# Stencil row product in two fp32r passes, with its operands split by ScalarE and VectorE

**Profile.** How to read it: one execution, slowest core, us unless ns; L and a number is a source line. 1 busy time by engine, 2 the same in 40 slices (tenths; PEclk the granted TensorE clock), 3 DMA queues, 4 the chain that set the end, 5 groups by cost and what they waited for, 6 DMA issues and landing times.

```text
span 399.8 us, 9006 instructions
## 1 busy us (share of the span) xinstructions
PE 370.1 (93%) x2342; PEld 324.8 (81%) x2343; DVE 334.5 (84%) x752; ACT 247.4 (62%) x601; POOL 132.8 (33%) x224
## 2 busy tenths in 40 slices
PE   7898995999999899999999999999999999987871
PEld 5886875989898798989898988888898989876750
DVE  1369999999769999999995999999995977987474
ACT  1545291757649494949495585858592855646552
POOL 0101161314325261616160434343330613443441
PEclk9898998999999999999999999999999999999997
DMA  7996890919139492939492585859490943212413
GB/s 216 334 375 230 272 331 7 322 30 324 27 98 273 142 271 81 294 97 293 104 291 71 193 208 184 216 173 228 169 232 0 297 104 61 56 33 54 88 28 105
DMA packets 31694, 69.07 MB, mean 173 GB/s; under 512 B 9266, under 2 KB 11826, under 8 KB 27570
## 3 DMA queue, kind: packets, MB, share of 16 engines
q1 hardware_dynamic: 24178, 55.39, 39.8%
q0 software_dynamic: 6768, 12.32, 18.6%
q10 hardware_dynamic: 720, 1.00, 0.7%
HBM read 64.48 MB, written 4.19 MB: 172 GB/s over the span
## 4 chain that ended last, share of the span: by engine, by line
PE 44%; DVE 22%; issue 13%; ACT 5%; POOL 2%; DMA 1%; DVEq 1%; ACTq 0%; SPq 0%; POOLq 0%
PE o_ps L1055 12%; PE h_ps L1027 11%; PE l2o_ps L1027 6%; PE l2h_ps L1027 4%; DVE wi_lo L863 3%; PE l2h_ps L1105 3%; DVE r L778 2%; PE pair_ps L1069 2%; PE l_ps L1165 2%; DVE stats L784 2%; PE l_ps L1166 2%; DVE f L829 1%; ACT r L549 1%; PE pair_ps L1142 1%; DMA p_plus<-edges 1%
## 5 line engine op out<-in xcount | busy, mean ns | idle before, releaser
L1055 PE MATMUL o_ps<-wo_sb,hT 128*128 128x256 f32 x512 | 118.3, 386 | 2.3 <-ACT hT L580 2.3
L1055 PEld LDWEIGHTS o_ps<-wo_sb,hT 128*128 128x128 f32 x512 | 96.2, 192 | 16.0 <-issue 2.6
L580 ACT ACTIVATE hT<-h_ps,wo_sb 128x256 f32<-128x256 f32 x128 | 51.9, 474 | 71.8 <-PE h_ps L1027 66.7
L1027 PE MATMUL h_ps<-xT_hi,wi_lo 128*128 128x256 f32 x256 | 73.7, 288 | 3.7 <-DVE wi_lo L863 2.9
L1027 PE MATMUL h_ps<-xT_hi,wi_hi 128*128 128x256 f32 x256 | 73.1, 286 | 0.0
L1027 PE MATMUL h_ps<-xT_lo,wi_hi 128*128 128x256 f32 x256 | 73.0, 285 | 0.0
L1027 PEld LDWEIGHTS h_ps<-xT_hi,wi_lo 128*128 128x128 f32 x256 | 49.8, 194 | 4.5 <-issue 4.4
L416 POOL TENSOR_TENSOR rstd<-mv,minus_half 128x2 f32<-128x2 f32 x16 | 11.1, 696 | 116.8 <-DVE mv L791 116.8
L1027 PEld LDWEIGHTS h_ps<-xT_lo,wi_hi 128*128 128x128 f32 x256 | 49.8, 194 | 0.1
L1027 PEld LDWEIGHTS h_ps<-xT_hi,wi_hi 128*128 128x128 f32 x256 | 49.7, 194 | 0.0
L549 ACT ACTIVATE r<-r,norm_shift,rstd 128x256 f32<-128x256 f32 x64 | 35.1, 605 | 9.8 <-POOL norm_shift L409 9.8
(11 more groups left out here) (135 smaller groups left out, 883.1 us busy)
## 6 DMA issues: line engine op xcount, KB each, us to landing
wo_sb<-in_wo SPq DMA_DIRECT2D x15, 1028.0 KB, 9.2
wi_sb<-in_wi SPq DMA_DIRECT2D x15, 1024.0 KB, 6.0
xT_sb<-in_xT SPq DMA_DIRECT2D x16, 256.0 KB, 2.6
x_sb<-in_x SPq DMA_DIRECT2D x16, 256.0 KB, 9.7
rows_sb<-in_rows SPq DMA_DIRECT2D x16, 256.0 KB, 11.1
x_sb<-in_bias POOLq DMA_DIRECT2D x16, 256.0 KB, 10.0
x<-in_bias POOLq DMA_DIRECT2D x16, 256.0 KB, 6.8
y<-in_beta POOLq DMA_DIRECT2D x15, 256.0 KB, 9.4
```

The lines of the kernel that those rows point to most:

```text
L580: nc.scalar.activation(hT[at.buf][:, it, :], h_ps[:, it % 4, :], ACT.Gelu, bias=wo_sb[at.buf][:, BI + it:BI + it + 1]).then_inc(h_act, 1)
L1027: mm = nc.tensor.matmul(target, lhs, rhs, start=(n == 0), stop=(n == len(passes) - 1))
L1055: mm = nc.tensor.matmul(o_ps[:, s, :], hT[at.buf][:, it, s * P:(s + 1) * P], wo_sb[at.buf][:, it * H:(it + 1) * H], start=(it == 0), stop= ...
```

**Starting point.**

- median of three runs: 401.46 us
- profiled execution: 401.49 us, span 399.8 us, mean granted clock 0.981
- TensorE matmul busy: 370.1 us (93%)
- VectorE busy: 334.5 us (84%)
- ScalarE busy: 247.4 us (62%)
- GpSimd busy: 132.8 us (33%)
- one step, 176.1 to 198.0 us: TensorE 21.63, VectorE 21.32, ScalarE 14.85 us busy
- one step, 198.0 to 220.0 us: TensorE 22.00, VectorE 17.68, ScalarE 15.72 us busy
- 48 fp32r passes of 128x256 in the chain, from 284.40 us: 5.76 us
- edge rows, from issue to landing (min/median/max of 16): 1.7/2.6/5.2 us

**Reference program.**

```python
def _L1_cond_ref(f, A_grid, B_grid, dt):
    Af = A_grid[None] * f[:, None]
    Bf = B_grid[None] * f[:, None]
    gradv_Af = _grad(Af[:, 0], 1) + _grad(Af[:, 1], 2)
    gradvv_Bf = _grad2(Bf[:, 0], 1) + _grad2(Bf[:, 1], 2) + _grad(_grad(Bf[:, 2], 2), 1) + _grad(_grad(Bf[:, 2], 1), 2)
    df = -gradv_Af + gradvv_Bf * 0.5
    f_new = f + df * dt[:, None, None]
    return jnp.maximum(f_new, 0.0)
```

**Patch.** The two shifted operands become one buffer `p_full`, and the constant matrices are copied once to fp32r (`shift_r`). After the edge rows have landed, ScalarE copies `p_full` to `p_hi` and VectorE subtracts to get `p_lo`; TensorE makes eight fp32r passes in place of four fp32 products. `euler_step` writes into `x2` and relu works in place there; `summed` is one buffer for both sums.

```diff
+            def rows_high(at):
+
+                if not at.on:
+                    return
+                if isinstance(at.n, int) and at.n == 0:
+                    act.wait_ge(consts_loaded, 32)
+                    nc.scalar.activation(shift_r[:], const_sb[:, 0:4], ACT.Copy).then_inc(shift_act, 1)
+                wait(act, edges_swapped, 32 * (at.n + 1))
+                wait(act, l1_mm, at.n)
+                nc.scalar.activation(p_hi[:], p_full[:], ACT.Copy).then_inc(rows_hi_act, 1)
...
                 x3_transposed(l3)
                 split(new, range(CHUNKS // 2, CHUNKS))
+                rows_high(ln0)
                 gelu_a(l2)
                 gelu_down(l3)
...
+            def rows_low(at):
+
+                dve.wait_ge(rows_hi_act, at.n + 1)
+                nc.vector.tensor_tensor(p_lo[:], p_full[:], p_hi[:].bitcast(F32), ALU.subtract).then_inc(rows_lo_done, 1)
...
                 if new.on:
                     split(new, range(CHUNKS) if not ln0.on else range(2))
+                if ln0.on:
+                    rows_low(ln0)
...
-                pe.wait_ge(edges_swapped, 32 * (at.n + 1))
+                pe.wait_ge(shift_act, 1)
+                pe.wait_ge(rows_lo_done, at.n + 1)
                 wait(pe, final_step, at.n)
                 for m, (plus, minus) in enumerate(((TP0, TM0), (TP1, TM1))):
-                    nc.tensor.matmul(l1_ps[:, m, :], const_sb[:, plus], p_plus[:, m, :], start=True, stop=False)
-                    mm = nc.tensor.matmul(l1_ps[:, m, :], const_sb[:, minus], p_minus[:, m, :], start=False, stop=True)
+                    for n, (part, matrix, side) in enumerate(((p_hi, plus, 0), (p_lo, plus, 0), (p_hi, minus, 1), (p_lo, minus, 1))):
+                        mm = nc.tensor.matmul(l1_ps[:, m, :], shift_r[:, matrix], part[:, side, m, :],
+                                              start=(n == 0), stop=(n == 3))
                 mm.then_inc(l1_mm, 1)
...
-                nc.vector.scalar_tensor_tensor(f_new[:], l1_ps[:], dt_sb[:, bass.ds(at.n, 1)], w[:], ALU.mult, ALU.add
+                nc.vector.scalar_tensor_tensor(x2[at.buf][:], l1_ps[:], dt_sb[:, bass.ds(at.n, 1)], w[:], ALU.mult, ALU.add
...
-                nc.scalar.activation(x2[at.buf][:], f_new[:], ACT.Relu).then_inc(relu_act, 1)
+                nc.scalar.activation(x2[at.buf][:], x2[at.buf][:], ACT.Relu).then_inc(relu_act, 1)
```

More of the change, by code:

```diff
@@ L158, in program @@
         sum3, square3 = sb("sum3", [P, ST]), sb("square3", [P, ST])
-        summed = sb("summed", [P, 2, ST, H])
+        summed = sb("summed", [P, ST, H])
         mean_neg = {k: sb(f"mean_neg{k}", [P, ST]) for k in (2, 3)}
@@ L164, in program @@
         f = sb("f", [P, ST, H])
-        p_plus, p_minus = sb("p_plus", [P, ST, H]), sb("p_minus", [P, ST, H])
+        p_lo, p_hi = sb("p_lo", [P, 2, ST, H], F32R), sb("p_hi", [P, 2, ST, H], F32R)
+        p_full = sb("p_full", [P, 2, ST, H])
+        p_plus, p_minus = p_full[:, 0], p_full[:, 1]
+        shift_r = sb("shift_r", [P, 4, P], F32R)
         edges = sb("edges", [P, 2, H])
@@ L172, in program @@
         w_end = sb("w_end", [P, 2, ST])
-        f_new = sb("f_new", [P, ST, H])
         x2 = [sb(f"x2_{i}", [P, ST, H]) for i in two]
@@ L221, in program @@
         edges_act, edges_swapped = sem("edges_act"), sem("edges_swapped")
+        shift_act, rows_hi_act, rows_lo_done = sem("shift_act"), sem("rows_hi_act"), sem("rows_lo_done")
         x_bias_added, x2_bias_added, y_beta_added = (
@@ L558, in sums @@
                 for s in range(ST):
-                    nc.scalar.activation(summed[:, 0, s], r[3][:, s], ACT.Identity, accum_out=sum3[:, s:s + 1]
+                    nc.scalar.activation(summed[:, s], r[3][:, s], ACT.Identity, accum_out=sum3[:, s:s + 1]
                                          ).then_inc(sum3_act, 1)
@@ L567, in squares @@
                 for s in range(ST):
-                    nc.scalar.activation(summed[:, 1, s], r[3][:, s], ACT.Square, bias=mean_neg[3][:, s:s + 1],
+                    nc.scalar.activation(summed[:, s], r[3][:, s], ACT.Square, bias=mean_neg[3][:, s:s + 1],
                                          accum_out=square3[:, s:s + 1]).then_inc(square3_act, 1)
@@ L909, in stencil_rows @@
                 wait(dve, l1_mm, at.n)
-                nc.vector.tensor_tensor(p_plus[:], gp_plus[:], f[:], ALU.mult).then_inc(prep_step, 1)
+                nc.vector.tensor_tensor(p_plus, gp_plus[:], f[:], ALU.mult).then_inc(prep_step, 1)
                 dve.wait_ge(prep_step, base + 1)
@@ L917, in stencil_rows @@
                                                ).then_inc(prep_step, 1)
-                nc.vector.tensor_tensor(p_minus[:], gp_minus[:], f[:], ALU.mult).then_inc(prep_step, 1)
+                nc.vector.tensor_tensor(p_minus, gp_minus[:], f[:], ALU.mult).then_inc(prep_step, 1)
                 dve.wait_ge(prep_step, base + 5)
@@ L924, in stencil_rows @@
                 dve.wait_ge(prep_step, base + 8)
-                nc.vector.tensor_tensor(p_plus[:], p_plus[:], dq[:], ALU.add).then_inc(prep_step, 1)
-                nc.vector.tensor_tensor(p_minus[:], p_minus[:], dq[:], ALU.subtract).then_inc(prep_step, 1)
+                nc.vector.tensor_tensor(p_plus, p_plus, dq[:], ALU.add).then_inc(prep_step, 1)
+                nc.vector.tensor_tensor(p_minus, p_minus, dq[:], ALU.subtract).then_inc(prep_step, 1)
             def stencil_columns(at):
```

**Outcome.** The edit cost 5.7% of the run time.

The changed kernel took 424.99 us, median of four runs (424.25 to 426.54), beside 401.91 us of the kernel before; the ratio is 1.057, 95% interval 1.0542 to 1.0599. It is slower by 23 us, and above the predicted range.

A forecast was written before the change was run, and what follows sets the result against it. VectorE was taken to bound most steps, TensorE the four with MLP index 2. About nine VectorE-bound steps growing 1.9 us each (17 us), one late landing and the drain's gain gave about +16 us: 417 us, range 409 to 422.

The forecast's parts named there:

- What bounds the kernel: In most Euler steps VectorE runs gapless, period 20.42 us; in four steps with MLP index 2 TensorE sets about 25 us.
- What TensorE's saving is worth: TensorE's stencil, 1.75 us of fp32 products against 0.96 us of fp32r passes per step; together about -1.5 us.
- the drain: Part of the kernel where TensorE's shorter stencil was counted to gain up to 0.8 us.
- the case named as the strongest against the forecast: If TensorE bounds most steps, its 0.8 us returns in all sixteen, VectorE's work hides: some 390 us; faster 0.05.
- The subtraction: On VectorE, a 128x1024 subtraction added per step, about 1.15 us on the engine that bounds.
- VectorE's new idle time: VectorE arrives at about 192.9 us, ScalarE's copy ends near 193.6: 0.75 us more idle in about nine steps.
- The landing: Edge rows, issued at 189.96 us, land 2.6 us later, at 192.6, ahead of ScalarE's copy.
- The long steps absorb it: The four steps with MLP index 2, where VectorE sits idle, take VectorE's added work and wait without growing.
- The sum: Whole kernel: 17 us from VectorE-bound steps, one late landing and the drain's gain make about +16 us.
- a late landing: One late landing of the edge rows, whose wait holds up everything behind it; counted in the sum without its own size.
- ScalarE's copy, relu in place, the shared buffer: Copy of 128x1024 put at about 1.05 us on ScalarE; relu in place and shared buffer change no wait.

**Why the prediction was wrong in size and right in its direction.**

The main cause of the loss is that the low part's subtraction, and the wait for the copy that it needs, were put into VectorE's list, which sets the length of most steps. With the wait for the edge rows' landing taken out and the subtraction kept, the kernel took 416.04 us; with the subtraction cut to 2 of 256 columns and the wait kept, 416.18 us; with both of these edits, 402.66 us, beside 424.99 us whole and 401.9 us before. So these two account for 22.3 of the 23 us. Steps in which TensorE's granted clock fell to 0.89 to 0.93 made the loss larger, but they came with these two: with both taken away, all twelve steps in the middle ran at 1.00.

- **What bounds the kernel** was that VectorE runs without a gap for 20.42 us in most steps, and TensorE sets about 25 us where the MLP index is 2. Right: with the subtraction alone left in, steps at full clock took 21.55 us, which is 20.42 plus its 1.13 us.
- **What TensorE's saving is worth** was put at 0.8 us a step that hardly shortens any: 0 to 0.2 us in the long steps and 0.8 us in the drain, 1.5 us in all. Right that it is worth next to nothing: eight fp32r passes in place of the four fp32 products, and nothing else, took 9.9 us off TensorE's busy time, 0.62 us a step, and gave 400.67 us, ratio 0.9985 (0.9953 to 1.0016). The 1.5 us did not come: in the changed kernel the long steps grew and the last four stretches took 68.0 us beside 67.9. This also settles the case named as the strongest against the forecast, 390 us if TensorE bounded most steps: it does not.
- **The subtraction** was put at 1.15 us a step. Right: 1.13 us by the steps of 21.55 us, 1225 ns from start to end. The Trainium skill, page "VectorE: DVE Perf Modes", section on the TRN2 errata, states (N+151)/0.96 ns for an fp32 tensor_tensor add; for 1024 elements that is an estimate of 1224 ns, and the trace agrees with 1225 ns.
- **VectorE's new idle time** is the step that failed, in size. It was put at 0.75 us in each of nine steps, all of it ahead of the subtraction, for the copy p_hi, so that a step would grow by 1.9 us and these steps by 17 us. Eight steps grew, by 2.54 us in the mean and 20.3 us in all; less the 1.13 us of the subtraction that leaves 1.4 us a step, nearly twice the forecast. Two things were behind it.
  - The landing, taken at its median of 2.6 us. In the changed kernel's steps at a granted 1.00 the edge rows were sent 14.6 to 14.7 us after hB_lo (the low part, made by VectorE, that TensorE's `layer2_out` waits for), as before, but took 2.9 to 3.1 us, so that VectorE waited 0.97 to 1.20 us for p_hi; one landing of 4.0 us cost 1.99 us. That the mean over all eight, 0.84 us, is so near 0.75 us is luck: four steps at a lower clock, where this wait was only 0 to 0.85 us, pull it down.
  - A wait that was put at nothing, that for `x2T_hi`, ScalarE's high part of the transposed stencil result. In the four steps at a granted 0.89 to 0.93, TensorE's slow products (in one step layer2_out and half of the hidden products took 6.54 us in the chain in place of 4.58) made ScalarE late, and VectorE waited 4.8 us in all for x2T_hi, beside 0.5 us in all before. The forecast held the rest of the step as it was; but now that the chain goes from hB_lo through TensorE's products, ScalarE's list, the edge transfer and the copy back to VectorE, every delay in that ring counts.
- **The long steps absorb it** was wrong by a little: three of the four grew by 0.46 to 0.48 us. ScalarE's copy, with its wait for the landing, stands ahead of the gelu that the MLP with index 2 needs. With the wait for the landing taken out, three of the four were as long as before.
- **The start** was left out of the sum; it grew by 1.4 us up to the first hB_lo. It grew as much with both costs taken away, so they are not its cause, which stays open.
- **The sum** was 17 us for the steps, nothing for the long steps and the start, and 1.5 us off, about 16 us with a late landing for which no figure was given. The profiled span grew by 20.3 us in the eight steps, 1.4 us in the long ones, 1.4 us at the start and 0.2 us at the end, 23.3 us.
- **ScalarE's copy, relu in place, the shared buffer** were taken to cost nothing beyond that wait. Right within half a per cent: with the other two costs gone, all of them and the fp32r passes together gave a ratio of 1.0026 (1.0000 to 1.0052).

Whether TensorE's lower clock was a third cause was tested too. Matmuls on zeros in its idle time brought the granted clock of the steps in the middle to 1.00, and the kernel took 426.49 us. ScalarE then came to the copy sooner (by 1.45 us in one step) and waited longer for the landing (2.55 us in place of 0.37). Over the eight steps VectorE's waits for x2T_hi fell from 4.8 to 2.3 us and those for p_hi rose from 6.7 to 10.1 us, so filling that idle time got none of the loss back.

Why the landing takes 1.7 us at one time and 3 us or more at another is only in part clear. In the changed kernel the seven transfers (second row of each pair) during which DMA was busy 0.02 to 0.11 of the time took 1.7 to 2.3 us until the copy p_hi began, and the seven with 0.75 to 0.87 took 2.8 to 4.0 us. So contention with the other loads fits, and with it that rows sent later in a slow step landed faster; but no run took the loads away, and the cause is not shown.

**What to carry to other kernels.**

Ask of each engine's new instruction whether that engine's list closes the step: 9.9 us of TensorE's busy time were worth next to nothing here, and 1.13 us a step on VectorE was paid in full, though TensorE showed 93% busy and VectorE 84%. When a new wait ties the bounding list to another engine, price the whole ring that it closes. Take a transfer in it at the time that it needs in that stretch (2.9 to 3.1 us here), not at its median over the run (2.6 us), and ask which engines will idle in the ring and at what clock they come back. Two costs can add up in the undisturbed steps and still not in the total: taking away either gave 9 us, taking away both gave 22.3 us, since the steps at a lower clock went only with both. So test them together as well.

**What the runs showed of the hardware.**

- TensorE's clock stood at its lower level, 1.2 GHz, from 140.5 to 146 us in the changed kernel (granted 0.50 and 0.52), after idle stretches of 1.84 us ahead of the expert product and 1.13 us ahead of layer2_out; it fell to 0.54 from 167 to 170 us after an idle stretch of 1.59 us, and stayed at 1.00 after one of 1.64 us ahead of 211.06 us. With four matmuls on zeros ahead of layer2_out, the steps from 118.6 to 356.3 us ran at 1.00.
- The time from issue to landing of the same two rows of 1 KB ranged from 1.6 to 4.0 us in one run: 1.7 to 2.3 us where DMA was busy 0.02 to 0.11 of the time, 2.8 to 4.0 us where it was 0.75 to 0.87.
